# Reordered loads at the start, VectorE's queue in each attention step, and shorter runs of unread products at the norms

## The diff under test

1. ACT's queue no longer loads the second half of `x`; SP's queue does, right behind the first half. ACT's queue begins with `ident`, then `vec`.
2. In each step from 1 on, DVE reads the first maximum ahead of the remainder of the queries, which moves from the end of the step before to behind it, and makes the remainder of the keys ahead of the shift rows. The readings of `LOW_IN_STEP` move from ahead of the second maximum to behind it and behind the remainder of the keys, but stay ahead of the shift rows. In step 0 the shift rows come ahead of the remainder of the keys.
3. `NORM_PRODUCTS` goes from 13 to 10.
4. `TWO_NORMS_PRODUCTS` goes from 24 to 20.

```diff
-START_PRODUCTS, FIRST_PRODUCTS, FILL_PRODUCTS, NORM_PRODUCTS, TWO_NORMS_PRODUCTS = 12, 2, 6, 13, 24
+START_PRODUCTS, FIRST_PRODUCTS, FILL_PRODUCTS, NORM_PRODUCTS, TWO_NORMS_PRODUCTS = 12, 2, 6, 10, 20
...
-                sp.dma_start(x[:, 0:QT, :], a["x"][:, 0:QT, :]).then_inc(x_in[0], 16)
+                for part in range(2):
+                    half_x = slice(part * QT, part * QT + QT)
+                    sp.dma_start(x[:, half_x, :], a["x"][:, half_x, :]).then_inc(x_in[part], 16)
...
             @block.scalar
             def _(act):
-                act.dma_start(x[:, QT:KT, :], a["x"][:, QT:KT, :]).then_inc(x_in[1], 16)
+                act.dma_start(ident[:], a["ident"]).then_inc(s["ident_in"], 16)
                 act.dma_start(vec[:], a["vec"]).then_inc(s["vec_in"], 16)
-                act.dma_start(ident[:], a["ident"]).then_inc(s["ident_in"], 16)
...
                 for i in STEPS:
+                    if i >= 2:
+                        for n in V_IN_STEP[i - 1]:
+                            values_lo(n)
                     if is_pair(i + 1):
                         maxima(i + 1, 0)
                     if i == 0:
                         values_lo(1)
+                    elif is_pair(i + 1):
+                        queries_lo(i + 1)
+                    if is_pair(i + 1):
+                        maxima(i + 1, 1)
+                    if is_pair(i + 2) and i:
+                        keys_lo(i + 2)
                     for g in LOW_IN_STEP[i]:
                         low_bits_of(g)
                     if is_pair(i + 1):
-                        maxima(i + 1, 1)
+                        shift_rows(i + 1)
                     if i == 0:
                         keys_lo(2)
-                    if is_pair(i + 1):
-                        shift_rows(i + 1)
-                    if is_pair(i + 2) and i:
-                        keys_lo(i + 2)
+                        for n in V_IN_STEP[0]:
+                            values_lo(n)
                     if i == PAIRS:
                         last_lo()
                     if is_pair(i - 2):
                         attention_out(i - 2)
                     if is_pair(i - 1):
                         normalise(i - 1)
-                    for n in V_IN_STEP[i]:
-                        values_lo(n)
-                    if is_pair(i + 2):
-                        queries_lo(i + 2)
```

## The program it belongs to

```python
h = att @ Wo + bo + x
y = _ln(h, lnm_s, lnm_b)
m = jax.nn.gelu(y @ W1 + b1) @ W2 + b2
return m + h
```

```python
x = x + _layernorm(attention(_layernorm(x)))
x = x + _layernorm(ffn(_layernorm(x)))
```

## The kernel as it stood

| | us |
|---|---|
| median of the two runs | 117.61 (117.2 to 118.02) |
| the profiled execution | 118.02 |
| its span on the slowest core, core 3 | 116.2 |
| spans of the 8 cores | 112.1 to 116.2 |

### Its profile

The page is one execution under the profiler, slowest core; times in us unless marked ns, Lnnn a source line. Parts: engine busy times, 40 slices in busy tenths (PEclk is TensorE's granted clock), DMA queues, the critical chain, the costliest instruction groups (busy, mean ns, idle before and its releaser), DMA issues.

```text
span 116.2 us, 2559 instructions; the slowest of 8 cores (112.1 to 116.2 us)
## 1 busy us (share of the span) xinstructions
PE 98.9 (85%) x993; PEld 73.7 (63%) x993; DVE 76.8 (66%) x167; ACT 63.5 (55%) x105; POOL 54.2 (47%) x63
## 2 busy tenths in 40 slices
PE   4935989799799999898998998979799998999600
PEld 2304545455578779586796997969558467898500
DVE  2634674677775859968599878547588826876750
ACT  0404371487989997698676856784017017455000
POOL 3240057007294998828658499882020222543220
PEclk9998555999999999999999999999999999999995
DMA  1796699999910000000000000000000000000001
GB/s 53 173 237 206 195 351 221 287 375 419 420 62 3 6 3 0 0 6 0 0 6 0 0 6 3 6 0 0 6 0 0 0 0 0 0 6 3 6 21 30
DMA packets 3638, 9.02 MB, mean 78 GB/s; under 512 B 670, under 2 KB 2216, under 8 KB 3624
## 3 DMA queue, kind: packets, MB, share of 16 engines
q1 hardware_dynamic: 2880, 8.52, 22.8%
q10 hardware_dynamic: 744, 0.30, 1.2%
HBM read 5.81 MB, written 0.13 MB: 51 GB/s over the span
## 4 chain that ended last, share of the span: by engine, by line
PE 50%; DVE 23%; DMA 7%; issue 6%; ACT 6%; POOL 3%; ACTq 2%; POOLq 1%; DVEq 0%
PE ps L402 7%; DMA fixed_in<-in_fixed 7%; DVE negp L829 6%; PE ps L335 6%; PE ps L284 5%; PE ps L302 4%; PE ps L501 4%; DVE val L861 3%; PE ps L246 3%; DVE k L816 3%; PE ps L253 3%; PE ps L386 3%; POOL plo L741 2%; DVE attT L854 2%; PE ps L260 2%
## 5 line engine op out<-in xcount | busy, mean ns | idle before, releaser
L741 POOL TENSOR_TENSOR plo<-p,phi 128x512 f16<-128x512 f32 x31 | 35.4, 1164 | 20.3 <-ACT phi L601 20.3
L592 ACT ACTIVATE p<-ps 128x512 f32<-128x512 f32 x32 | 17.4, 596 | 9.5 <-PE ps L340 5.8
L829 DVE TENSOR_REDUCE negp<-ps 128x2 f32<-128x1024 f32 x16 | 19.5, 1221 | 3.2 <-PE ps L302 2.7
L601 ACT ACTIVATE phi<-p 128x1024 f16<-128x1024 f32 (+1 forms) x17 | 17.1, 1009 | 0.8
L335 PE MATMUL ps<-q,k 64*128 64x256 f32 x192 | 15.2, 280 | 0.0
L335 PEld LDWEIGHTS ps<-q,k 64*128 64x128 f32 x192 | 14.3, 185 | 0.7
L363 PE MATMUL ps<-val,phi 128*128 128x65 f16 x128 | 13.4, 193 | 0.6 <-POOL plo L741 0.6
L365 PE MATMUL ps<-val,phi 128*128 128x64 f16 x128 | 13.3, 194 | 0.0
L366 PE MATMUL ps<-val,plo 128*128 128x65 f16 x128 | 13.3, 192 | 0.0
L363 PEld LDWEIGHTS ps<-val,phi 128*128 128x128 f16 x128 | 11.7, 96 | 1.8 <-issue 0.8
L365 PEld LDWEIGHTS ps<-val,phi 128*128 128x128 f16 x128 | 11.8, 97 | 0.1
(11 more groups left out here) (146 smaller groups left out, 203.7 us busy)
## 6 DMA issues: line engine op xcount, KB each, us to landing
wf<-in_wf SPq DMA_DIRECT2D x3, 768.0 KB, 7.8
wfr<-wf SPq DMA_DIRECT2D x3, 768.0 KB, 11.0
wv<-in_wv SPq DMA_DIRECT2D x1, 512.0 KB, 7.2
wf<-in_wf SPq DMA_DIRECT2D x1, 512.0 KB, 11.2
wo<-in_wo SPq DMA_DIRECT2D x1, 512.0 KB, 12.2
wfr<-wf SPq DMA_DIRECT2D x1, 512.0 KB, 9.8
wqk<-in_wk SPq DMA_DIRECT2D x2, 192.0 KB, 7.9
wqk<-in_wq SPq DMA_DIRECT2D x2, 192.0 KB, 8.0
```

Of the source, the lines that this page charges most:

```text
L592: act.activation(p32[:, c, h, :], ps[:, st_bank("s", n), :], ACT.Exp, scale=1.0 / ROOT)\
L601: act.activation(phi[j % 2][:, c, h, :], p32[:, c, h, :], ACT.Copy).then_inc(s["phi_made"], 1)
L741: pool.tensor_tensor(plo[j % 2][:, c, h, :], p32[:, c, h, :], phi[j % 2][:, c, h, :], ALU.subtract)\
L829: dve.tensor_reduce(negp[:].rearrange("p (h w) -> p h w", h=2)[:, :, t], ps[:, bank:bank + 2, :], AX, ALU.max, negate=True).then_inc(s["ma ...
```

## A guess before measuring

It took PE's start (waiting for the identity, then low clock), DVE's order in the loop and unread products at the norms as the bounds: 118.0 - 6.4 (start) - 1.0 (loop) - 1.0 (norms) = 109.6 us, range 108.2 to 112.3.

## On the chip

Run time went down by 6.6%.

| | us |
|---|---|
| before, median of 12 executions | 118.03 |
| the changed kernel, median of 13 | 112.8 (108.74 to 114.32) |
| ratio, undisturbed executions alone | 0.934 (0.928 to 0.940) |
| the profiled execution of the changed kernel | 112.78 |

What follows compares the result with a forecast made beforehand.

Steps and rivals of the forecast that it cites:

- The identity and the turns: In the start, ident lands at about 4 us, so PE turns the first half at 6.76, done by 8.1.
- fixed_in near 6: In the start, the fixed_in load lands near 6 us, ahead of zq's need; other bound 8.85, with wv.
- w_top becomes what is late: In the start, w_top runs from 9.25 to 10.47 and replaces the identity as the late item; first scores at 11.2.
- On cores where wv lands later, a few tenths more: In the start, L328 comes at 15.4, and at 15.6 on the slowest core, whose wv load lands later.
- The clock rival: In the start, PE's clock falls all the same on some core: up to 2.6 us, so 110.8 to 112.2; chance 0.22.
- The loop, 1.0: In the loop's steps, DVE's new order saves 2.1 us and loses 0.44, 0.46 and 0.2: 1.0 us gained.
- the three full steps: Loop steps 2, 3 and 4, seen from their second scores: each wins PE's whole wait of 0.59 us, together 1.8.
- The step before: The loop step ahead of steps 2 to 4, with no transposed pair yet: gains between 0 and 0.59 us, taken as 0.3.
- Step 0: First loop step: shift rows ahead of the keys' remainder delay the values' remainder, costing 0 to 0.42 us, taken as 0.2.
- step 5: Loop step 5: keys' remainder and one weight reading stand behind the second maximum, costing at most 0.46 us, taken whole.
- step 6: Loop step 6: two weight readings, 1.27 us, stand behind the second maximum, so L328 starts 0.44 us later.
- The norms, 1.0: At the norms, fewer unread products let PE turn earlier: 0.8 us at norm x, 0.2 at norm h, 1.0 in all.

Runs made afterwards that it cites:

- the best kernel: The changed kernel with five unread products ahead of the w_top product, and the mended order of steps 5 and 6: 108.36 us, ratio 0.936.
- Mending steps 5 and 6: Changed kernel, weight readings ahead of the second maximum in steps 5 and 6, step 5's keys' remainder behind the shift rows: 110.09 us, ratio 0.949.

## Looking back

### Why the prediction was right and wrong

The forecast of 109.6 is 0.6 above the median of the short executions, 109.0. The median of all, 112.8, lies just above its range. The sign was right, with 0.94 on it. By its steps:

**The identity and the turns** (L415 near 6.8): right. Core 3 has 6.46, the others 6.05 to 7.38. The identity's landing on core 3, 7.4 before, is what was said, 3.3:

```profile
ident<-in_ident ACTq DMA_DIRECT2D x1, 64.0 KB, 3.3
```

On cores 0, 1 and 5 the second half of x came later, and DVE idled 0.75 to 1.60 for it; that half was costed at nothing, at most 0.4.

**fixed_in near 6**: missed. It landed at 6.0 on core 4 and at 7.27 on core 3, and zq waited for it there. This cost nothing, since w_top was later still.

**w_top becomes what is late**: right on all cores, and on the five that kept their clock L330 is at 15.3 to 16.2, forecast 15.6.

**"On cores where wv lands later, a few tenths more"**: this step failed, and with it the median. The sum had already kept wv's landing at 8.85, though wv is issued 0.46 later: on core 3 it took its 7.2 again, and w_top began at 9.37 and not at 9.25. On cores 4, 7 and 0 it began at 9.81, 10.22 and 10.40. On cores 4 and 7 DVE waits 1.3 for wv, on cores 0, 3 and 6 only 0.4 to 0.6. On cores 4 and 7 that puts its product L806 behind the start of POOL's first key remainder, L720, and from there it waits for POOL's end. Nine such products stand in the profiles of the changed kernel and of five experiments; each ended 0.01 to 0.02 behind L720 (12.23 and 12.22 on core 4, 11.62 and 11.61 in the best kernel), and took 0.33 to 1.21 in place of 0.16. In the kernel with the late w_top product all eight ended so behind POOL's next instruction. The reduction L805 just ahead, with one operand in SBUF, ran beside POOL's instruction and kept its 1.22. The Trainium skill (SBUF — State Buffer, SBUF: two separate sides) has such a rule: VectorE with two SBUF inputs and a GpSimd instruction that reads SBUF lock each other out, and the later one waits for the whole of the other. L806 has two SBUF inputs, and the trace agrees in all of these places, with the numbers above. A kernel that gives L806 another form was not run, so that the form is what matters is argued from the traces and not shown. Why wv lands later on some cores is open.

The further step, from the wait to the clock, is counted. Where PE had stood 2.72 for w_top (five cores of four profiles), the clock fell each time, and L330 came at 18.7 to 20.4. Of eight cores that waited 1.23 to 1.65, four fell, for a shorter time: they took 5.6 to 5.7 from the scores to L330, which came at 16.76 to 18.64. The other four took 4.18. Core 0 of the changed kernel is one that fell, after 1.23 and without a delay by POOL. None of the others of these kernels fell behind this wait. By spans and clocks, a core that falls in one execution of a kernel can stay up in the next. The clock rival had this place ("PE will still wait from about 9.7 to 10.5") and this price (110.8 to 112.2, where the fallen executions took 112.8 to 114.3), but a chance of 0.22 where it came in 8 of 13: with eight cores, one that is unlucky is enough. The prediction had named the sign itself: any core at 0.50 behind 8 us, and spans within 1.5 of each other. Cores 0, 4 and 7 have 0.50 from about 12 on, and the spans lie 4.6 apart. The rival's price was short because on the fallen cores the scores were late too, by 1.7 (13.00 against 11.29), and that stands ahead of the 2.8 of the clock.

**The loop, 1.0**: the mechanism was right, the term mis-sized. By the second scores of core 3 the three full steps gave 0.49, 0.47 and 0.45, not 0.59. One part of it is in the lines above: 0.33 pass from the start of the last keys product to the scores, where I took 0.22. The step before gave 0.25 (0.3 said). Step 0 cost 0.04 (0.2), step 5 0.54 (0.46), step 6 0.47 (0.44). The sum is 0.6. Mending steps 5 and 6 brought 0.9.

**The norms, 1.0**: right in size. Norm x gave 0.77 (0.8 said), and norm h 0.14 (0.2) up to its first product behind the turn, since the second tile comes when it came. But at norm x the products still end last; that turn does not start on DVE's release, as I had said it would.

**What no step had**: the 1.8 us at the end. They lie behind the last instruction that the sum looked at, and come from the fetch that no longer falls into the output. On core 3 the accounts close with them: 21.97 - 15.47 = 6.5 in the start, 0.6 in the loop, 0.9 at the norms, 1.8 at the end, together 9.8, and the span went from 116.2 to 106.4. That the forecast is so near the short executions is therefore partly luck: without the nine fetches they would be at 110.8, 1.2 above it.

On what the low clock costs, the cores that stayed at full clock took 4.18 from the scores to L330 and core 4 took 6.96; the difference is 2.5% of its span. The Trainium skill (TensorE: Matmul & The Clock Gate, The HAM clock gate) puts the penalty of the ramp at under 1% of a typical kernel's span, and the trace again does not agree.

### What to carry to other kernels

When a wait is taken away, look at what is late next on every core and not on one, and ask for each small instruction there what runs on the neighbouring engine at that moment: on core 4 a delay of 0.4 us in a load became 1.4 by an instruction of POOL's and 4.5 by the clock. With eight cores the slowest decides, so a mishap that a single core has now and then is common in the time. And compare a page's small lines (instruction fetches, the landing of the last transfer) before and after: they explained the 1.8 us that no edit had aimed at.

### What the hardware showed that was not expected

- The last 64 KB on ACT's queue land in 1.6 to 1.8 us where no instruction fetch runs beside them, and in 2.7 to 4.5 where one does (53 cores of seven profiles). A fetch of 16 KB, 0.9 us and more, holds back the nine packets of one DMA engine of 16.
- VectorE's product of 128 x 1 took up to 1.21 us in place of 0.16, each time until POOL's instruction ended.
- With no unread products at the norms, seven of eight cores fell to 1.2 GHz at both norms and took 1.8 to 3.9 us longer behind the first shift product; with 10 and 20, none.
